# A transformer layer over 16 batches: the end of a batch and the residual input kept in DRAM, one input buffer, six score stacks, every load issued by SyncE

## The chip, the cores and the metric

The kernel runs on one core of a Trainium2 chip. That core has five engines that follow their own instruction streams and wait for each other through semaphores: TensorE (PE in the profile; PEld is its weight load), VectorE (DVE), ScalarE (ACT), GpSimd (POOL) and SyncE (SP), which here only issues DMAs. SBUF is the on-chip memory of 128 partitions, PSUM the accumulators (eight banks of 128 x 512 floats here), DRAM the large memory outside. The metric is the device time of one execution in microseconds (us); lower is better.

## The reference

The input is `x` of 16 batches x 512 x 512 floats. Four parts follow each other, batch by batch:

```python
x = L0(x, A_grid, B_grid, dt)                      # a finite-difference step on each 512x512 field, then max(., 0)
# L1: transformer layer, 16 heads of 32, mask and a dense bias (16 heads x 512 x 512 per batch)
x  = _ln(x) * (1.0 + scale) + shift                # scale, shift from the step's embedding
q, k, v = x @ Wq + bq, x @ Wk + bk, x @ Wv + bv
scores = einsum('bhqd,bhkd->bhqk', q / sqrt(32), k) + attention_bias
probs  = softmax(where(src_mask, -inf, scores))
x = x + (einsum('bhqk,bhkd->bhqd', probs, v) merged @ Wo + bo)
h = _ln(x) * g2 + beta2
x = x + gelu2(h @ W1 + b1) @ W2 + b2               # 512 -> 2048 -> 512
# L2: adapter with one expert per batch, then a layer norm
y = up(expert(gelu(x @ down_W.T + down_b)) + emb) + x
y = (y - mean) * rsqrt(var + eps) * ln_gamma + ln_beta
# L3: each group of four columns turned in two planes by the angles theta, phi of the batch
out = [x0*ct + x1*st, -x0*st + x1*ct, x2*cp + x3*sp, -x2*sp + x3*cp]
```

All is float32; the products with weights are made as three products of a high and a low part, so each product of 128 x 512 by 512 costs 12 matmuls.

## The kernel before

`field_step` does L0 for all batches and leaves `x1` in DRAM; `prepare` makes the small tables; `layers` does the rest and takes most of the time. `layers` is a software pipeline written out by hand. It runs 17 passes `n` of 64 slots `s`. A slot is one step of attention: one block of 128 queries of one head (4 heads in a group, 4 groups, 4 query blocks). In every slot TensorE makes a block of scores (`score_block`, L935 and L936, three slots ahead), VectorE adds the bias and takes the row's extreme (`score_step`, L1115), ScalarE takes the exponential (`exp`, L733), TensorE turns the block (`turn_block`, L944), ScalarE copies it (`copy_turned`, L741), and each fourth slot TensorE multiplies it with V (`pv`, L965).

Into the slots of pass `n`, tables at the head of the file put the work of three batches: the attention of batch `n`; for batch `a = n - 1` the output projection (`O_AT`, slots 3 to 6), the turn of its normed result (slots 8, 9), the feed-forward (`FF1_AT`, `FF2_AT`, slots 11 to 44), the sum and its turn (slots 44, 46), the adapter (slots 48, 50) and its way up (`UP_AT`, slots 52, 53, 55, 56); for batch `c = n + 1` its load, norm, turn, first Q and K (slots 45, 47) and V (`V_AT`, slots 49, 51, 54, 58). Every engine walks through the same slots in the same order, so an instruction that waits holds all that stands behind it on its engine. A slot with neither a product with weights nor another long matmul is called a bare slot below: 57, 59 to 63 and 0 to 2 are bare.

What the change touches, as it was: the end of batch `a` (statistics, norm, gain `gamma`, offset `beta`, turn by the angles) stands in slots 52 to 62 of its own pass. VectorE makes statistics and norm, GpSimd multiplies by `gamma` (L696), adds `beta` (L654) and makes the four sine products (L703, L704), VectorE adds them up (L1216), and SyncE stores `tok` at slot 0 (L629). On GpSimd the mask of the next batch (`number_mask`, L554, slots 49, 53, 57, 61) stands between these. The input of a batch stays in one of two buffers `xin` until the output projection adds it (L1148). The scores of a head need its Q and K copied from 32 partitions to four groups of 32 (`stack`, one place per head of a group, four DMAs of 128 KB each); ScalarE issues these DMAs itself (`load_stack`, L776). Their landing is waited for by TensorE (L935), and by ScalarE before it writes the next group's parts (`q_hi`, L756). SyncE issues all other loads in the order of the slots: bias blocks (L511), weights in their two parts (L602), the input, the rows of scale and shift and the mask (slot 8).

Of the kernel before, what the change touches and what calls it, by code (L numbers as in the profile page):

```python
# [16 lines left out]
F32 = mybir.dt.float32  # L17
# [7 lines left out]
P = 128  # L25
# [4 lines left out]
TB = S // P  # L30
# [26 lines left out]
X_TURN_AT = (36, 38, 40, 42)  # L57
# [3 lines left out]
BO_AT, B2_AT, UP_B_AT = (43, 44, 50, 51), (13, 15, 17, 19), (45, 46, 47, 48)  # L61
ROTATE_AT = (57, 59, 61, 62)
# [376 lines left out]
def layers(nc, keep, prepare_with, x1, mask, bias, ada_rows, split_w, expert_T, Wq, bq, Wk, bk, Wv, bv, Wo, bo, W1, b1, W2, b2, g2, beta2,  # L439
# [3 lines left out]
    with ExitStack() as ctx:  # L443
# [13 lines left out]
        xin = [sb(f"xin{u}", [P, TB, D]) for u in range(2)]  # L457
# [3 lines left out]
        stats, agg, fence = sb("stats", [P, TB, 6]), sb("agg", [P, TB, 2]), sb("fence", [P, 8])  # L461
        var, rstd = sb("var", [P, TB]), sb("rstd", [P, TB])
# [3 lines left out]
        stack = sb("stack", [P, HG, 2, S], F32R)  # L466
# [9 lines left out]
        x_in, ada_in, mask_in, sel_in, out_done = (sem(n) for n in ("x_in", "ada_in", "mask_in", "sel_in", "out_done"))  # L476
        raw_in, bias_in, stack_in = ([sem(f"{n}{u}") for u in range(count)] for n, count in (("raw_in", RAWS), ("bias_in", PAIRS), ("stack_in", HG)))
# [15 lines left out]
        normed, gained, affine, sined, out_ready = (sem(n) for n in ("normed", "gained", "affine", "sined", "out_ready"))  # L493
# [6 lines left out]

        def load_x(sp, b):
            sp.dma_start(xin[b % 2][:], rows_of(x1, b)).then_inc(x_in, 16)
# [37 lines left out]
        def variance(v, link, src, q, ready):  # L540
# [4 lines left out]
            link(v.bn_aggr(agg[:, q, :], stats[:, q, :]))  # L545
            v.tensor_scalar(var[:, q:q + 1], agg[:, q, 1:2], EPS, None, ALU.add).then_inc(ready, 1)  # L546
# [19 lines left out]
        def early_statistics(link, v):  # L566
            v.wait_ge(x_in, 16)
            for q in range(TB):
                variance(v, link, xin[0], q, var_x)
# [3 lines left out]
        with nc.Block() as block:  # L573

            @block.sync
            def _(sp):
                def load_ada(b):
# [29 lines left out]
                store_split(-3)  # L607
                for slot in (-2, -1):
                    store_split(slot)
                    load_split(slot)  # L610
                for n in range(B + 1):
                    a, c = n - 1, n + 1
                    for s in range(SLOTS):
                        t = SLOTS * n + s
                        if s % 2 and t + 7 < BLOCKS:
# [723 lines left out]
```

## Time and profile before

| what | us |
|---|---|
| time before, median of 3 runs | 4931.61 (4925.1 to 4934.63) |
| the profiled execution's own time | 4909.39 |
| its span from first to last instruction | 4907.6 |
| TensorE busy | 4241.5 (86%) |
| VectorE busy | 2707.0 (55%) |
| ScalarE busy | 2027.9 (41%) |
| GpSimd busy | 914.3 (19%) |

Busy times overlap, so they don't add up. TensorE's busy time holds stretches at the lower of its two clocks (1.2 in place of 2.4 GHz; the mean granted clock is 0.934), in which the same matmul takes longer. A row of the timeline gives the start, the busy time, the engine, the line and, in square brackets, how long the engine sat idle before and what ended that. Issuing a DMA is not counted as busy.

### The profile page before, as it was taken

How to read it: one execution, taken by the hardware profiler on the slowest of the kernel's cores; microseconds unless marked ns; L12 is line 12 of the kernel's file. 1: busy time of each engine (PE TensorE's matmuls, PEld its weight loads, DVE VectorE, ACT ScalarE, POOL GpSimd, SP SyncE). 2: the span in 40 equal slices, each digit the busy share in tenths (PEclk: the TensorE clock that was granted, in tenths of full speed). 3: DMA queues.
4: the chain of work that ended last, by engine and by line, in shares of the span. 5: the costliest groups of instructions: out<-in, count | busy, mean ns of one | idle time of the engine just before them, and what ended most of it. 6: DMA issues, size and time to landing. Idle time of an engine off the chain costs nothing.

```text
span 4907.6 us, 71478 instructions
## 1 busy us (share of the span) xinstructions
PE 4241.5 (86%) x25720; PEld 3084.0 (63%) x25720; DVE 2707.0 (55%) x5272; ACT 2027.9 (41%) x4312; POOL 914.3 (19%) x909
## 2 busy tenths in 40 slices
PE   6993789798988979798988989898989989897977
PEld 3442557575766757575766757575767667575755
DVE  8993445554555555555555555555555555555454
ACT  0002555444444444444444544444444444444431
POOL 0002023303021121303030121203030211213032
PEclk9996999898999989898989989898989999898988
DMA  3225768565656666565756667565767566665633
GB/s 119 104 96 155 209 211 262 173 214 172 215 167 215 198 198 213 172 217 159 239 172 201 190 203 215 176 205 166 232 177 216 166 216 199 199 214 161 212 120 102
DMA packets 399002, 914.07 MB, mean 186 GB/s; under 512 B 46000, under 2 KB 67296, under 8 KB 398656
## 3 DMA queue, kind: packets, MB, share of 16 engines
q1 hardware_dynamic: 315968, 757.39, 47.7%
q10 hardware_dynamic: 82176, 151.06, 12.3%
q8 instruction: 212, 3.47, 0.3%
q14 instruction: 134, 1.10, 0.1%
q0 software_dynamic: 512, 1.05, 0.1%
HBM read 715.94 MB, written 58.79 MB: 158 GB/s over the span
## 4 chain that ended last, share of the span: by engine, by line
PE 61%; DMA 10%; DVE 6%; POOL 5%; ACT 4%; ACTq 3%; issue 3%; SPq 0%; DVEq 0%; POOLq 0%
PE bank L874 41%; DMA stack<-parts 9%; PE bank L944 6%; PE bank L935 4%; PE bank L965 4%; PE bank L936 3%; ACTq L776 3%; ACT probT L741 2%; PE bank L897 1%; POOL res L703 1%; POOL tok L654 1%; PE bank L951 1%; POOL tok L696 1%; DVE prob L1115 1%; DVE stats L542 1%
## 5 line engine op out<-in xcount | busy, mean ns | idle before, releaser
L741 ACT ACTIVATE probT<-bank 128x512 f32<-128x512 f32 x1024 | 607.7, 593 | 1536.7 <-PE bank L944 1532.5
L1115 DVE CUSTOM_DVE_ANT_0 prob<-bank,prob 128x512 f32<-128x512 f32 x1024 | 704.6, 688 | 920.3 <-PE bank L936 904.5
L733 ACT ACTIVATE prob<-prob,low 128x512 f32<-128x512 f32 x1024 | 733.7, 717 | 444.1 <-issue 225.0
L874 PE MATMUL bank<-zT,w 128*128 128x512 f32 x3072 | 798.5, 409 | 22.8 <-issue 19.6
L874 PE MATMUL bank<-w,gparts 128*128 128x512 f32 x3072 | 791.9, 407 | 11.7 <-DVE gparts L1172 11.1
L944 PE MATMUL bank<-ident,prob 128*128 128x128 f32 x4096 | 656.8, 285 | 137.5 <-ACT probT L741 125.1
L935 PE MATMUL bank<-stack 128*128 128x512 f32 x1024 | 521.4, 509 | 280.6 <-DMA stack<-parts 146.4
L944 PEld LDWEIGHTS bank<-ident,prob 128*128 128x128 f32 x4096 | 526.0, 147 | 326.2 <-ACT prob L733 128.1
L874 PEld LDWEIGHTS bank<-zT,w 128*128 128x128 f32 x3072 | 576.2, 190 | 165.2 <-issue 40.6
L874 PEld LDWEIGHTS bank<-w,gparts 128*128 128x128 f32 x3072 | 578.3, 191 | 136.7 <-issue 20.0
L651 POOL TENSOR_TENSOR rstd<-var,minus_half 128x1 f32<-128x1 f32 x192 | 123.3, 646 | 1811.8 <-DVE var L546 1811.7
L935 PEld LDWEIGHTS bank<-stack 128*128 128x128 f32 x1024 | 202.3, 198 | 378.3 <-issue 210.0
L936 PE MATMUL bank<-mask_add,mask_eye 128*128 128x512 bf16 x1024 | 422.7, 413 | 0.0
L874 PE MATMUL bank<-xT,w 128*128 128x512 f32 x1536 | 392.5, 404 | 8.8 <-DVE xT L1092 7.8
L1178 DVE TENSOR_SCALAR gel<-bank,b_col 128x512 f32<-128x512 f32 x256 | 192.2, 751 | 303.0 <-PE bank L874 297.1
L874 PEld LDWEIGHTS bank<-xT,w 128*128 128x128 f32 x1536 | 289.8, 190 | 74.5 <-issue 9.5
L654 POOL TENSOR_TENSOR xin<-xin,bo_row 128x512 f32<-128x512 f32 x64 | 93.9, 1486 | 1066.9 <-PE bank L897 1066.9
L874 PE MATMUL bank<-w,xT 128*128 128x512 f32 x768 | 229.0, 454 | 8.4 <-ACT V_last L785 8.4
L1172 DVE TENSOR_TENSOR gparts<-gel,gparts 128x512 fp32r<-128x512 f32 x256 | 191.9, 750 | 38.8 <-ACT gparts L844 38.5
L965 PE MATMUL bank<-probT,V_main 128*32 128x128 f32 x6144 | 210.1, 278 | 0.0
L936 PEld LDWEIGHTS bank<-mask_add,mask_eye 128*128 128x128 bf16 x1024 | 102.6, 100 | 170.1 <-issue 124.7
L874 PE MATMUL bank<-w,zT 128*128 128x512 f32 x768 | 199.9, 410 | 10.1 <-DVE zT L1138 9.9
(175 smaller groups left out, 5208.1 us busy)
## 6 DMA issues: line engine op xcount, KB each, us to landing
w<-split_w SPq DMA_DIRECT2D x720, 512.0 KB, 4.4
prob<-in_fside_Bx16xSxS SPq DMA_DIRECT2D x512, 512.0 KB, 3.8
stack<-parts ACTq DMA_DIRECT2D x1024, 128.0 KB, 6.5
split_w<-w SPq DMA_DIRECT2D x48, 512.0 KB, 3.6
field<-in_x SPq DMA_DIRECT2D x16, 1024.0 KB, 5.4
x<-total ACTq DMA_DIRECT2D x16, 1024.0 KB, 5.9
xin<-x SPq DMA_DIRECT2D x16, 1024.0 KB, 9.3
out<-tok SPq DMA_DIRECT2D x16, 1024.0 KB, 6.3
```

The source lines that it names most:

```text
L654: pool.tensor_tensor(dst, src, row[name][:], ALU.add).then_inc(done, 1)
L733: act.activation(prob[:, m % PROBS, :], prob[:, m % PROBS, :], ACT.Exp, bias=low[:, i:i + 1], scale=-1.0, accum_out=total[:, gg % 2, i:i + ...
L741: act.activation(probT[:, m % TURNED, :], turned[:], ACT.Copy).then_inc(turn_copied, 1)
L776: act.dma_start(stack[DH * quad:DH * (quad + 1), j, :, :].bitcast(F32), parts[DH * j:DH * (j + 1), q:q + step + 1:step, :].bitcast(F32)).t ...
L874: mm = te.matmul(dst, stat(hs, k), mov(hm, k), start=start and n == 0, stop=stop and n == count - 1)
L935: te.matmul(score[:], stack[:, j, 0, q * P:(q + 1) * P], stack[:, j, 1, :], start=True, stop=False)
L936: te.matmul(score[:], mask_eye[:], mask_add[:, q, :], start=False, stop=True).then_inc(score_full, 1)
L944: mm = te.transpose(turned[:, k * P:(k + 1) * P], prob[:, m % PROBS, k * P:(k + 1) * P], ident[:])
L965: mm = te.matmul(context[DH * j:DH * (j + 1), q * P:(q + 1) * P], held, probT[:, (HG * quad + j) % TURNED, k * P:(k + 1) * P], start=k == ...
L1115: v.tensor_tensor_reduce(prob[:, m % PROBS, :], score[:], prob[:, m % PROBS, :], -1.0, MIN_START, ALU.add, ALU.min, low[:, i:i + 1]).then_ ...
L1172: v.tensor_tensor(gparts[:, f % 2, 1, :], gel[:, 1, :], gparts[:, f % 2, 0, :].bitcast(F32), ALU.subtract).then_inc(g_lo, 1)
L1178: v.tensor_scalar(gel[:, 1, :], proj[:], col["b1"][:, f:f + 1], 0.5, ALU.add, ALU.mult).then_inc(f_wide, 1)
```

## The change

Five edits are made together.

1. The sum that goes into the last norm is stored (`kept_y`, slot 57), read back into `tok` in the next pass (slot 11) and finished there (`finish`: statistics, norm, rotation in slots 15 to 38, store at slot 39). Gain and offset move from GpSimd to two instructions of VectorE (`affine_norm`). Only the last batch is still finished in its own pass.
2. The residual input is stored (`kept_x`, slot 53) and read back into `tok` (slot 50) for the output projection; so one buffer `xin` is enough, and the next input is loaded at slot 1 in place of slot 8, and normed in slots 12 to 28 by two VectorE instructions per block in place of three.
3. `stack` has six places in place of four.
4. SyncE issues the stack loads, at the slots of `STACK_AT`, written out per head.
5. The last store goes in four pieces.

```diff
-STACK_AT = (9, 10, 9, 9)
+STACK_AT = ((49, 50, 57, 58), (10, 10, 10, 11), (20, 21, 25, 26), (34, 35, 41, 42))
+STACKS = 6
-LOAD_X_AT, STATS_AT, ADAPT_AT, EXPERT_AT = 8, 18, 26, 20
+LOAD_X_AT, LOAD_Y_AT, EXPERT_AT = 1, 11, 20
+STATS_AT, ADAPT_AT, X_TURN_AT = (12, 14, 16, 20), (22, 24, 26, 28), (36, 38, 40, 42)
+Y_STATS_AT, AFFINE_AT, ROTATE_AT, STORE_AT = (15, 21, 23, 25), (27, 29, 34, 35), (30, 32, 36, 38), 39
-ROTATE_AT = (57, 59, 61, 62)
+KEEP_X_AT, X_BACK_AT, KEEP_Y_AT = 53, 50, 57
...
+                def load_stack(gg, j):
+                    place, _ = head_in(gg, j)
+                    h = HG * gg + j
+                    if h >= STACKS:
+                        sp.wait_ge(score_full, 16 * ((h - STACKS) // HG) + 12 + (h - STACKS) % HG + 1)
+                    sp.wait_ge(qk_hi, 2 * gg + 2)
+                    sp.wait_ge(qk_lo, 2 * gg + 2)
+                    for quad, (q, step) in enumerate(((0, 2), (1, 1), (0, 3), (1, 2))):
+                        sp.dma_start(stack[DH * quad:DH * (quad + 1), place, :, :].bitcast(F32),
+                                     parts[DH * j:DH * (j + 1), q:q + step + 1:step, :].bitcast(F32)).then_inc(stack_in[place], 16)
...
+                        if s == LOAD_Y_AT and n >= 2:
+                            sp.wait_ge(z_turned, KB * n)
+                            sp.wait_ge(y_kept, 16 * (n - 1))
+                            sp.dma_start(tok[:], rows_of(kept_y, n - 2)).then_inc(y_in, 16)
-                        if s == 0 and n >= 2:
+                        if s == STORE_AT and n >= 2:
                             sp.wait_ge(out_ready, 2 * TB * (n - 1))
                             sp.dma_start(rows_of(out, n - 2), tok[:]).then_inc(out_done, 16)
+                        if s == X_BACK_AT and n < B:
+                            if a >= 0:
+                                sp.wait_ge(y_biased, TB * n)
+                            sp.wait_ge(x_kept, 16 * c)
+                            sp.dma_start(tok[:], rows_of(kept_x, n)).then_inc(x_back, 16)
+                        if s == KEEP_X_AT and c < B:
+                            sp.wait_ge(xin_biased, TB * c + TB)
+                            sp.dma_start(rows_of(kept_x, c), xin[:]).then_inc(x_kept, 16)
+                        if s == KEEP_Y_AT and 1 <= n < B:
+                            sp.wait_ge(up_read, TB * n)
+                            sp.dma_start(rows_of(kept_y, a), res[:]).then_inc(y_kept, 16)
...
+                def affine_norm(dst, src, q, kind, gain, offset):
+                    link(v.scalar_tensor_tensor(dst[:, q, :], src[:, q, :], agg[kind][:, q, 0:1], gain[:], ALU.subtract, ALU.mult))
+                    return v.scalar_tensor_tensor(dst[:, q, :], dst[:, q, :], rstd[kind][:, q, :], offset[:], ALU.mult, ALU.add)
...
+                def finish(b, s):
+                    for q in range(TB):
+                        if s == Y_STATS_AT[q]:
+                            if q == 0:
+                                v.wait_ge(y_in, 16 * (b + 1))
+                            variance(v, link, tok, q, "y", var_y)
+                        if s == AFFINE_AT[q]:
+                            gain_offset(b, q, tok)
                         if s == ROTATE_AT[q]:
+                            rotate(b, q)
```

On GpSimd, from the adapter's way up in one pass to the roots of the next pass's first norm, the kernel before has these rows (the first part of them):

```order
L651 TENSOR_TENSOR rstd<-var,minus_half 128x1 x2
L696 TENSOR_TENSOR tok<-tok,gamma_row 128x512
L654 TENSOR_TENSOR tok<-tok,beta_row 128x512
L703 TENSOR_SCALAR res<-tok,scal 128x128
L704 TENSOR_SCALAR res<-tok,scal 128x128
L703 TENSOR_SCALAR res<-tok,scal 128x128
L704 TENSOR_SCALAR res<-tok,scal 128x128
L554 TENSOR_SCALAR mask_add<-mask 128x512
```

and the changed kernel has, at the same place, whole:

```order
L709 TENSOR_TENSOR xin<-xin,bo_row 128x512 x2
L709 TENSOR_TENSOR res<-tok,up_b_row 128x512 x4
L562 TENSOR_SCALAR mask_add<-mask 128x512
L709 TENSOR_TENSOR xin<-xin,bo_row 128x512 x2
L562 TENSOR_SCALAR mask_add<-mask 128x512 x3
L696 TENSOR_TENSOR rstd_z<-var_z,minus_half 128x1 x4
```

The roots of the last norm, gain, offset and sine products are gone from between the masks; the sine products now stand in the middle of the pass.

On SyncE, from slot 49 of a pass to the output projection of the next, the kernel before has only bias blocks, weights and the store of the result (its stack loads stand on ScalarE):

```order
L511 DMA prob<-in_fside_Bx16xSxS 128x2x512 x5
L602 DMA w<-split_w 128x1024 x4
L511 DMA prob<-in_fside_Bx16xSxS 128x2x512 x3
L629 DMA out<-tok 128x4x512
L511 DMA prob<-in_fside_Bx16xSxS 128x2x512 x3
L602 DMA w<-split_w 128x1024 x4
```

The changed kernel has at that place, from slot 53 on (the rows of L593 are one stack load of four DMAs):

```order
L670 DMA kept_x<-xin 128x4x512
L519 DMA prob<-in_fside_Bx16xSxS 128x2x512
L593 DMA stack<-parts 32x2x512
L593 DMA stack<-parts 32x1024
L593 DMA stack<-parts 32x2x512 x2
L519 DMA prob<-in_fside_Bx16xSxS 128x2x512
L673 DMA kept_y<-res 128x4x512
L593 DMA stack<-parts 32x2x512
L593 DMA stack<-parts 32x1024
L593 DMA stack<-parts 32x2x512 x2
L621 DMA w<-split_w 128x1024 x4
L519 DMA prob<-in_fside_Bx16xSxS 128x2x512 x4
```

Between the bias block of slot 57 and that of slot 59 there stood four weight loads; now 1 MB of `kept_y` and one stack load stand there too, ahead of the weights. The stack loads of the group's third and fourth heads are now issued at slots 57 and 58.

On VectorE, in the middle of the feed-forward, the changed kernel has in slots 26 and 27 (L1233, L1224 and L1230 are the feed-forward's own, L1166 the score step):

```order
L1233 SCALAR_TENSOR_TENSOR gel<-gel 128x512
L1115 SCALAR_TENSOR_TENSOR xin<-xin,agg_x,scale_row 128x512
L1116 SCALAR_TENSOR_TENSOR xin<-xin,rstd_x,shift_row 128x512
L1166 ISA prob,low<-bank,prob 128x512
L1166 ISA low 128x1
L1224 TENSOR_TENSOR gparts<-gel,gparts 128x512
L1230 TENSOR_SCALAR gel<-bank,b_col 128x512
L1115 SCALAR_TENSOR_TENSOR tok<-tok,agg_y,gamma_row 128x512
L1116 SCALAR_TENSOR_TENSOR tok<-tok,rstd_y,beta_row 128x512
```

The two instructions on `tok` belong to the batch before and stood in no slot of the feed-forward earlier; the two on `xin` were three.

## Rows read from the trace of the kernel before

**Rows 1.** The page: shares of the chain that ended last, by engine.
```profile
PE 61%; DMA 10%; DVE 6%; POOL 5%; ACT 4%; ACTq 3%; issue 3%; SPq 0%; DVEq 0%; POOLq 0%
```

**Rows 2.** The stores at slot 0 (L629): count, ns, first and last start in us.
```profile
L629 SPq DMA_DIRECT2D out<-tok x15: 384/469/1715, 939.8 to 4735.7; - x15
```

**Rows 3.** A pass: length; busy PE, PEld, DVE, ACT, POOL; TensorE clock, DMA share, GB/s.
```profile
1210.90:1482.10 271.20, 240.50 (x1554) 181.77 (x1552) 146.11 (x313) 122.85 (x265) 53.33 (x53) 0.94 0.64 196
```

**Rows 4.** Timeline of TensorE: two first products of the feed-forward, two slots apart.
```profile
2404.18 3.15 PE L874 MATMUL bank<-zT,w 128*128 128x512 f32 x12
...
2411.54 3.15 PE L874 MATMUL bank<-zT,w 128*128 128x512 f32 x12
```

**Rows 5.** Timeline of TensorE, slot 54 of one pass to slot 3 of the next.
```profile
2536.54 3.14 PE L874 MATMUL bank<-w,xT 128*128 128x512 f32 x12
...
2552.44 0.79 PE L935 MATMUL bank<-stack 128*128 128x512 f32 x1 [6.17 <-DVE low L1115]
...
2553.13 5.47 PE L874 MATMUL bank<-w,xT 128*128 128x512 f32 x12
...
2588.57 3.03 PE L874 MATMUL bank<-w,zT 128*128 128x512 f32 x12 [0.51 <-DVE zT L1138]
```

**Rows 6.** Timeline of VectorE in slot 57.
```profile
2551.23 0.55 DVE L1074 TENSOR_SCALAR tok<-res,agg,rstd 128x512 f32<-128x512 f32 x1 [5.40 <-POOL rstd L651]
```

**Rows 7.** Timeline of GpSimd: two adds of 128 x 512 and a sine product.
```profile
2389.57 1.81 POOL L654 TENSOR_TENSOR res<-res,b_row 128x512 f32<-128x512 f32 x1
...
2559.15 1.27 POOL L654 TENSOR_TENSOR tok<-tok,beta_row 128x512 f32<-128x512 f32 x1
2560.53 0.90 POOL L703 TENSOR_SCALAR res<-tok,scal 128x128 f32<-128x128 f32 x1
```

**Rows 8.** Timeline of ScalarE, slots 45 and 62.
```profile
2509.68 0.63 ACT L756 ACTIVATE parts<-wide 128x512 fp32r<-128x512 f32 x1 [6.90 <-DMA stack<-parts]
...
2565.45 1.92 ACTq L776 DMA_DIRECT2D stack<-parts  x3
```

**Rows 9.** Timeline of TensorE, slots 47 and 48.
```profile
2511.64 0.63 PE L944 MATMUL bank<-ident,prob 128*128 128x128 f32 x4 [1.15 <-ACT probT L741]
...
2514.78 1.09 PE L951 MATMUL bank<-ident,scales 128*128 128x128 f32 x4 [2.05 <-ACT probT L741]
2515.52 1.20 PE L874 MATMUL bank<-zT,down_hi 128*128 128x512 f32 x2
...
2520.74 0.60 PE L944 MATMUL bank<-ident,prob 128*128 128x128 f32 x4
```

**Rows 10.** Timeline of VectorE in the feed-forward.
```profile
2390.16 1.76 DVE L1172 TENSOR_TENSOR gparts<-gel,gparts 128x512 fp32r<-128x512 f32 x1
...
2405.26 0.69 DVE L1172 TENSOR_TENSOR gparts<-gel,gparts 128x512 fp32r<-128x512 f32 x1
2407.37 0.75 DVE L1178 TENSOR_SCALAR gel<-bank,b_col 128x512 f32<-128x512 f32 x1 [1.42 <-PE bank L874]
2408.28 0.69 DVE L1115 CUSTOM_DVE_ANT_0 prob<-bank,prob 128x512 f32<-128x512 f32 x1 [0.15 <-PE bank L936]
2408.96 0.69 DVE L1181 SCALAR_TENSOR_TENSOR gel<-gel 128x512 f32<-128x512 f32 x1
```

**Rows 11.** Timeline of TensorE, slot 13.
```profile
2354.49 0.47 PE L935 MATMUL bank<-stack 128*128 128x512 f32 x1 [1.65 <-DMA stack<-parts]
```

**Rows 12.** Timeline of TensorE in the first pass: bare slots without waits for loads.
```profile
547.54 0.50 PE L935 MATMUL bank<-stack 128*128 128x512 f32 x1 [0.35 <-DVE low L1115]
...
554.43 0.50 PE L935 MATMUL bank<-stack 128*128 128x512 f32 x1 [0.35 <-DVE low L1115]
```

**Rows 13.** Stretches of 3 us: columns as in Rows 3.
```profile
2340.00:2343.00 3.00, 3.00 (x19) 2.29 (x21) 0.42 (x1) 1.59 (x4) 0.00 (x0) 1.00 1.00 376
...
2568.00:2571.00 3.00, 1.63 (x22) 0.87 (x15) 0.00 (x0) 1.42 (x5) 0.00 (x0) 0.50 1.05 280
```

**Rows 14.** Two bias loads (L511) issued at 2560.6 and 2567.2: us to landing.
```profile
DMA to landing us min/median/max: 10.8/12.3/13.9
```

More of the change, by code:

```diff
@@ L437, in _, with layers @@
                 mm.then_inc(picked, 1)
-def layers(nc, keep, prepare_with, x1, mask, bias, ada_rows, split_w, expert_T, Wq, bq, Wk, bk, Wv, bv, Wo, bo, W1, b1, W2, b2, g2, beta2,
+def layers(nc, keep, prepare_with, x1, mask, bias, ada_rows, split_w, kept_x, kept_y, expert_T, Wq, bq, Wk, bk, Wv, bv, Wo, bo, W1, b1, W2, b2, g2, beta2,
            down_b, up_b, gamma, beta, out):
@@ L456, in layers @@
         sel_T = sb("sel_T", [A, A])
-        xin = [sb(f"xin{u}", [P, TB, D]) for u in range(2)]
+        xin = sb("xin", [P, TB, D])
         tok, res = sb("tok", [P, TB, D]), sb("res", [P, TB, D])
@@ L607, in _ @@
                 store_split(-3)
+                for j in range(HG):
+                    load_stack(0, j)
                 for slot in (-2, -1):
@@ L614, in _ @@
                         t = SLOTS * n + s
+                        for j in range(HG):
+                            for g in range(1, G) if n < B else ():
+                                if s == STACK_AT[g][j]:
+                                    load_stack(G * n + g, j)
+                            if s == STACK_AT[0][j] and c < B:
+                                load_stack(G * c, j)
                         if s % 2 and t + 7 < BLOCKS:
@@ L658, in _ @@
                 for q in range(TB):
-                    root(var_x, rstd_x, q + 1, q)
+                    root("x", var_x, rstd_x, q + 1, q)
                 split_lo(-3)
@@ L751, in q_hi @@
                     if c == 0 and gg:
-                        for j in range(HG):
-                            act.wait_ge(stack_in[j], 64 * gg)
+                        for place, landed in (head_in(gg - 1, j) for j in range(HG)):
+                            act.wait_ge(stack_in[place], landed)
                     act.wait_ge(qk_read, 2 * gg + c + 1)
@@ L792, in _ @@
                     q_hi(0, 0, c)
-                for j in range(HG):
-                    load_stack(0, j)
                 for q in range(TB):
@@ L1272, in program @@
     split_w = nc.dram_tensor("split_w", [len(FRESH), P, 2 * D], F32).ap()
+    kept_x, kept_y = (nc.dram_tensor(name, [B, S, D], F32).ap() for name in ("kept_x", "kept_y"))
     field_step(nc, x, A_grid, B_grid, dt, slope_blocks, curve_blocks, edge_rows, edge_coefs, x1)
@@ L1281, in program @@
                                                          expert_b, emb, freqs, lane, identity, ada_rows)
-        layers(nc, keep, prepare_with, x1, mask, bias, ada_rows, split_w, expert_T, Wq, bq, Wk, bk, Wv, bv, Wo, bo, W1, b1, W2, b2, g2, beta2,
+        layers(nc, keep, prepare_with, x1, mask, bias, ada_rows, split_w, kept_x, kept_y, expert_T, Wq, bq, Wk, bk, Wv, bv, Wo, bo, W1, b1, W2, b2, g2, beta2,
                down_b, up_b, gamma, beta, out)
```

167 lines of the change are left out of this document (88 added, 79 removed).

## The prediction

> **What bounds the kernel now.** I read the chain of waits first. TensorE has 61% of it, DMA 10%, GpSimd 5%, and ScalarE's issuing of DMAs 3% [rows 1]. So TensorE's products set the pace, and a fifth of the time lies in waits that other engines and loads end last. Then the length of a pass: the stores at slot 0 of the passes 2 to 16 run from 939.8 to 4735.7 us, 14 passes of 271.1 us [rows 2], and I take pass 1 for the same. In one such stretch TensorE is busy for 240.5 us and the 16 DMA engines for 0.64 of their time [rows 3]. 15 x 271.1 = 4067 of the 4907.6 us of the span, so the question is what one pass gives. TensorE's timeline of a pass tells where it waits. In slots 11 to 44 it hardly does: two first products of the feed-forward begin 7.36 us apart [rows 4], and that is filled with matmuls. The waits stand in four places: slot 57, slots 45 to 48, slot 13, and the stretch from the V product of slot 58 to the output projection of slot 3.
>
> **The change part by part, per pass.**
>
> *A, slot 57.* TensorE waits 6.17 us for VectorE's score step [rows 5]. VectorE in turn stood 5.40 us at the norm of the batch's end, waiting for a root on GpSimd [rows 6], which came behind gain, offset and sine products (1.27 us for an add of 128 x 512, 0.90 for one form of sine product [rows 7]). After the wait the V product runs at the lower clock and takes 5.47 us where the one of slot 54 took 3.14 [rows 5]. All of that work leaves slots 52 to 62, and what stays there on VectorE is one add per block. The wait goes: 6.17 + 2.33 = 8.5 us.
>
> *B, slots 45 to 48.* ScalarE stands 6.90 us at slot 45 until the last stack loads of the group have read the parts [rows 8], and all behind it is late: the copies of y's turn, then TensorE's waits of 1.15 and 2.05 us, then the down product at the lower clock, 2515.52 to 2520.74, that is 5.2 us for 12 matmuls that take 3.1 elsewhere [rows 9, 5]. Sum 5.3. Now the first two heads of the group go at slots 34 and 35 and the last at 42, some 12 us before slot 45. VectorE's own low parts of y (0.69 each [rows 10]) still follow the K product, and I leave 0.8 for that: 4.5 us.
>
> *C, slot 13.* TensorE waits 1.65 us for a stack load [rows 11] that was issued beside 1.75 MB of input, rows and mask (slot 8). Those now go at slot 1. But slots 10 and 11 now hold 16 issues on SyncE at some 0.64 us (1.92 for three on ScalarE [rows 8]), 10 us, ahead of a bias block and the return of `kept_y`. I take 1.5 us, between 2 and -2.
>
> *D, from the V product of slot 58 to the output projection.* That takes 2553.13 + 5.47 = 2558.60 to 2588.57, 30.0 us [rows 5], for eight bare slots and two parts of slots. Part of it is ScalarE issuing (about 2.5 us per head [rows 8], three heads there), part the stack loads landing. Four bare slots of the first pass without a wait for loads take 554.43 - 547.54 = 6.9 us, 1.72 each [rows 12]; 9.3 such slots are 16 us. That would be a gain of 14. It is not free, since the DMA engines are full there: 280 GB/s at a share of 1.05 [rows 13]. From slot 57 on the queue of SyncE now holds one stack load (0.52 MB), a bias block (0.52), `kept_y` (1.05), the second stack load (0.52), four weights (2.10) and the bias block of slot 59 (0.52): 5.2 MB, begun some 3 us before the end of the V product. At 280 GB/s that takes 18.7 us; with the weights at the 376 GB/s of a stretch of pure loads [rows 13], 17.2. The last block so lands 14 to 16 us after the V product. In the kernel before, such a block took 10.8 to 13.9 us from issue to landing at this place [rows 14], which from an issue at +4 gives 15 to 18; I take 16.5. It is wanted by the score step of slot 63, at 1 + 4.3 x 1.72 = 8.5 us. So TensorE waits 8 us there; four slots remain (6.9), and the lower clock after the wait (0.50 [rows 13]) costs some 2.5 more: 26.5 us in place of 30. Gain 3.5, between -6 (all lands 9 us later) and 14 (nothing waits).
>
> *E, slots 12 to 38.* VectorE gets four statistics, eight gain-and-offset instructions and eight rotations, and loses four of the twelve norm instructions of the input. In a pair of slots its own work is 0.75 + 4 x 0.69 + 0.16 = 3.7 us, with the score step twice [rows 10]. The heaviest pairs (slots 26 and 27, 28 and 29) get four instructions of two SBUF operands, 2.8 us more at 0.69: 6.5 of 7.36. The products hide it. What it costs without that cover: an add on GpSimd beside it held a low part for 1.76 in place of 0.69 us [rows 10, 7]. The sine products are now in slots 27 to 38. I take -0.5, between 0 and -21 (a rival below).
>
> ScalarE is rid of 64 issues a pass, 41 us; where TensorE sets the pace they cost nothing, and where they cost they are in B and D. The Trainium skill ("DMA: Bandwidth & Descriptors", Issuing engines are not separate DMA queues) says that issuing from several engines saves only issue time on a sequencer, usually small beside the transfer; here the trace differs on "small", with 0.64 us an issue for a transfer of 128 KB, and by the page alone B and D would get only their waits for landings.
>
> `kept_x` (slots 53 and 50) adds 2 MB a pass, and the store goes from slot 0 to slot 39. The engines' mean share is 0.64 [rows 3], and the instructions that wait for these three stand five slots or more behind them, so 0; without that cover each costs 3.7 us, 1.05 MB at 280 GB/s.
>
> Sum: 8.5 + 4.5 + 1.5 + 3.5 - 0.5 = 17.5 us a pass, 15 passes 262. The first pass has stack issues on ScalarE too but no end of a batch: 8. In the last pass gain and offset leave GpSimd (eight adds at 1.27, 10.2 us) for four more VectorE instructions (2.8): 7.5. Together 278. The profiled execution took 4909.4 us, 22 less than the median of the runs shown; 4931.6 - 278 = 4653.6, forecast 4650. What is late next is the bias block of slot 59, and after it TensorE's products.
>
> **The rivals.**
>
> *The end of the pass runs free.* Loads and stores together go faster than 280 GB/s, or the bias blocks slip past them; then D gives 14, a pass 28, and the time is 4931.6 - 15 x 28 - 15.5 = 4496. For it: 376 GB/s with loads alone [rows 13]. Against: the blocks that took 10.8 us and more [rows 14].
>
> *The one queue holds more than it frees.* Stack loads had a queue of their own; now they stand in line behind `kept_y` and weights, and 5.2 MB drain later than reckoned. C falls to 0 and D to -6: 8.5 + 4.5 - 6 - 0.5 = 6.5 a pass, 4931.6 - 97.5 - 15.5 = 4819.
>
> *VectorE becomes the bound in slots 12 to 38, and the kernel gets slower.* Each operand pair read from SBUF can be held by a GpSimd instruction, at 1.07 us a time (1.76 - 0.69 [rows 10]). The heaviest pairs have 0.9 us left. Per pass 16 sine products and four adds stand there. From 17 holds that reach TensorE the gain is gone; with all 20, -21.4 in place of -0.5, a pass is 3.4 us longer: 4931.6 + 51 - 15.5 = 4967. Against: beside the sine products of slots 52 to 62 VectorE's instructions are short in the timeline, and in most pairs 2 us and more are free. The Trainium skill ("SBUF — State Buffer", SBUF: two separate sides) has this as a rule: VectorE with two SBUF inputs and GpSimd share a pair of ports, and whoever starts first keeps it for the whole instruction; that the low part took 1.76 us beside an add agrees. By the rule alone, with half a sine product lost each time (0.45), 16 of them cost 7 us a pass and the time would be 4650 + 15 x 7 = 4755.
>
> That the change does not do what it says is not among them: the order of the instructions shows the moved work in its new slots.
>
> **How the numbers follow.** The forecast 4650 gets 0.60, with its own range 4580 to 4730 (D from 0 to 7, C and E within 2). The free end gets 0.18, the one queue 0.12, VectorE 0.07, no change 0.03. Two in ten outside: 4510 cuts about half of the free end, 4790 most of the queue's case and VectorE's. This kernel's measurement can tell 0.2%, 10 us, from no change; faster by more is the first three cases, 0.90, same 0.03, slower 0.07.
>
> **What would show it.** A right: no wait over 2 us before the scores of slot 60, and a V product of 3.1 us in slot 58. B: ScalarE's wait at L756's place gone, a down product near 3 us. D: VectorE or TensorE waiting in slots 62 to 64 for the bias tile `prob` that SyncE loads, 24 to 28 us from V to output projection, DMA share near 1 there. E: feed-forward pairs still 7.4 us apart. A pass of 253 to 254 us. Wrong: pairs above 8 us, or the projection more than 30 us behind V, or less than 18.

## The result, and the profile after

The changed kernel takes 4537.5 us (median of 4 runs, 4527.6 to 4539.8), the kernel before, run beside it, 4932.0 (4925.1 to 4934.6): a ratio of 0.920, 95% interval 0.918 to 0.922. The forecast was 4650 us with a range of 4510 to 4790. The direction and the range held, but 394 us went where 278 were reckoned; the time lies between the forecast and the rival "the end of the pass runs free" (4496), below the range 4580 to 4730 that the forecast's own mechanism was given.

The profiled execution took 4539.8 us with a span of 4538.0, 369.6 us below the profiled one of before. The other 25 us are the choice of execution: that of before was 22 us under its median, that of after is 2 over. So the working has to explain 369.6 us, and it had 278.

The page after, the chain that ended last by engine (to be read beside [rows 1]):

```profile
PE 76%; DMA 4%; SPq 3%; DVE 3%; ACT 2%; issue 2%; POOL 1%; POOLq 0%; DVEq 0%; ACTq 0%
```

TensorE went from 61% to 76%, DMA from 10 to 4, GpSimd from 5 to 1. SPq was 0% and is 3%: SyncE's issuing, which now holds the stack loads. One pass of after, in the columns of [rows 3]:

```profile
2110.00:2359.47 249.47, 235.32 (x1560) 179.00 (x1559) 144.49 (x314) 121.62 (x267) 43.95 (x45) 0.97 0.74 231
```

The pass is 249.5 us long, and TensorE is idle for 14 of them where it was idle for 31; the DMA share rose from 0.64 to 0.74. The expert's product stands once in each of the passes 1 to 16 (two matmuls). Its line in the kernel before and in the changed kernel, with first and last start:

```profile
L1007 PE MATMUL bank<-gel,sel_T x32: 592/592/697, 889.5 to 4870.6; 128*128 128x512 f32 x32
```

```profile
L1044 PE MATMUL bank<-gel,sel_T x32: 592/592/697, 863.1 to 4506.0; 128*128 128x512 f32 x32
```

So 26 us are won before pass 1 reaches slot 50, 338 from there to the last of these products, and 5 behind it.

For every kernel of this study I took the starts of the 1024 score matmuls (one per slot, L935 before, L972 after), and from them the mean length of each slot over the passes 2 to 13. A slot's length here runs from the start of its scores to the start of the next ones, so a wait ahead of the scores of slot 58 counts in slot 57. Summed by place, in us per pass (the first column of numbers is the whole pass):

```
kernel            pass    56-58  59 to 3  45-48  11-16     8    20    the other slots
before           273.0     16.8     32.7   22.4   30.5   3.1   4.6   163.0
after            249.2      8.1     28.5   15.9   27.7   2.4   3.6   163.0
keep_y_late      245.3      8.1     25.5   15.9   26.9   2.4   3.6   162.9
both_late        240.9      8.1     21.3   15.9   26.7   2.4   3.6   162.9
both_61          242.2      8.1     21.8   15.9   27.6   2.4   3.6   162.9
act_issue        255.3      8.1     29.7   15.9   31.9   2.4   3.6   163.7
four_places      262.8      8.1     33.9   20.5   31.5   2.4   3.6   162.9
four_small_store 260.0      8.1     33.6   17.8   31.6   2.4   3.6   162.9
four_act         271.4      8.1     35.3   24.3   34.4   2.4   3.6   163.4
before_sync      263.8     16.7     30.7   17.0   28.7   3.1   4.6   162.9
before_affine    268.5     12.1     32.5   22.2   30.8   3.1   4.6   163.2
before_both      259.3     12.6     30.9   16.6   28.5   3.1   4.6   163.1
affine_heap      253.5      8.1     28.2   15.9   27.2   2.4   3.6   168.1
```

That is the map of the change: 23.8 us a pass, all of it in six places; all the other slots together are the same to 0.1 us.

Slots 56 to 58, TensorE after (beside [rows 5]):

```profile
2627.12 0.50 PE L972 MATMUL bank<-stack 128*128 128x512 f32 x1
...
2627.50 3.15 PE L910 MATMUL bank<-w,xT 128*128 128x512 f32 x12
```

No wait ahead of the scores, and the V product takes 3.15 us. Slots 45 to 48, ScalarE at the line of L756 (now L807), and TensorE's down product (beside [rows 8, 9]):

```profile
2342.15 0.62 ACT L807 ACTIVATE parts<-wide 128x512 fp32r<-128x512 f32 x1
```

```profile
2349.96 0.63 PE L988 MATMUL bank<-ident,scales 128*128 128x128 f32 x4 [0.31 <-ACT probT L792]
2350.34 0.71 PE L910 MATMUL bank<-zT,down_hi 128*128 128x512 f32 x2
...
2352.99 0.39 PE L910 MATMUL bank<-zT,down_lo 128*128 128x512 f32 x1
```

The 6.90 us of ScalarE are gone, and the product takes 3.0 us (2350.34 to 2353.38). The end of the pass: TensorE, VectorE, and the landing of the bias block that SyncE issued at 2637.5:

```profile
2645.73 0.80 PE L972 MATMUL bank<-stack 128*128 128x512 f32 x1 [5.47 <-DVE low L1166]
...
2656.20 2.12 PE L910 MATMUL bank<-w,zT 128*128 128x512 f32 x8 [0.24 <-issue]
```

```profile
2644.98 0.69 DVE L1166 CUSTOM_DVE_ANT_0 prob<-bank,prob 128x512 f32<-128x512 f32 x1 [5.30 <-DMA prob<-in_fside_Bx16xSxS]
```

```profile
DMA to landing us min/median/max: 7.4/7.4/7.4
```

The wait stands where it was forecast, for the tile that was named, in the score step of slot 63. It is 5.5 us long, not 8; in 12 of 14 passes VectorE waits 4.8 to 6.0 us there, in two 3.0 and 3.2. From the V product's end (2630.65) to the output projection pass 25.6 us. The stretch from that end to the landing, and three stretches after it, columns as in [rows 3]:

```profile
2630.65:2645.00 14.35, 7.09 (x66) 4.51 (x64) 4.73 (x13) 8.64 (x20) 1.86 (x1) 0.96 1.03 357
...
2645.00:2648.00 3.00, 2.10 (x6) 1.20 (x6) 1.37 (x4) 0.13 (x1) 0.00 (x0) 0.50 0.55 201
2648.00:2651.00 3.00, 2.39 (x9) 1.74 (x10) 0.39 (x1) 2.43 (x6) 0.00 (x0) 0.50 0.00 0
2651.00:2654.00 3.00, 3.00 (x37) 1.89 (x36) 0.74 (x3) 0.63 (x2) 0.00 (x0) 0.50 0.39 134
```

The DMA engines are full until the block has landed (share 1.03, beside [rows 13]). TensorE's granted clock falls to 0.50 during its wait and stays there until 2654.1, some 8 us behind the wait.

### The profile page after: what moved, and what is told of

Its sections match the earlier page's. It is cut to its first block, busy times and chain, and to the rows that moved or that the text cites. A ratio compares the mean times of both kernels' runs of the same rounds, so it can differ in the third digit from the quotient of the medians.

```text
span 4538.0 us, 71444 instructions
## 1 busy us (share of the span) xinstructions
PE 4140.4 (91%) x25720; PEld 3028.7 (67%) x25720; DVE 2664.4 (59%) x5272; ACT 2010.5 (44%) x4312; POOL 763.8 (17%) x781
## 4 chain that ended last, share of the span: by engine, by line
PE 76%; DMA 4%; SPq 3%; DVE 3%; ACT 2%; issue 2%; POOL 1%; POOLq 0%; DVEq 0%; ACTq 0%
PE bank L910 48%; PE bank L981 9%; PE bank L972 5%; PE bank L1002 5%; PE bank L973 4%; DMA prob<-in_fside_Bx16xSxS 3%; SPq L593 2%; PE bank L933 2%; ACT probT L792 1%; PE bank L1051 1%; PE bank L988 1%; DVE prob L1166 1%; SPq L621 0%; DVE zT L1212 0%; DMA raw<-in_L_cond_Wv 0%
## 5 line engine op out<-in xcount | busy, mean ns | idle before, releaser
L1166 DVE CUSTOM_DVE_ANT_0 prob<-bank,prob 128x512 f32<-128x512 f32 x1024 | 704.9, 688 | 778.1 <-PE bank L973 677.5
L910 PE MATMUL bank<-zT,w 128*128 128x512 f32 x3072 | 818.3, 416 | 22.1 <-issue 18.9
L910 PE MATMUL bank<-w,gparts 128*128 128x512 f32 x3072 | 781.1, 403 | 1.5 <-DVE gparts L1224 1.0
L981 PE MATMUL bank<-ident,prob 128*128 128x128 f32 x4096 | 636.2, 279 | 84.5 <-ACT probT L792 72.1
L910 PEld LDWEIGHTS bank<-zT,w 128*128 128x128 f32 x3072 | 590.3, 194 | 169.8 <-issue 39.8
L981 PEld LDWEIGHTS bank<-ident,prob 128*128 128x128 f32 x4096 | 510.2, 143 | 266.1 <-issue 109.5
L972 PE MATMUL bank<-stack 128*128 128x512 f32 x1024 | 511.8, 500 | 121.6 <-DVE low L1166 115.5
L973 PE MATMUL bank<-mask_add,mask_eye 128*128 128x512 bf16 x1024 | 410.6, 401 | 0.0
L1230 DVE TENSOR_SCALAR gel<-bank,b_col 128x512 f32<-128x512 f32 x256 | 192.1, 751 | 312.5 <-PE bank L910 307.9
L972 PEld LDWEIGHTS bank<-stack 128*128 128x128 f32 x1024 | 198.9, 194 | 201.6 <-DVE low L1166 138.6
L705 POOL TENSOR_SCALAR raw<-tok,scal 128x128 f32<-128x128 f32 x128 | 124.4, 972 | 566.3 <-DVE tok L1116 566.3
L1224 DVE TENSOR_TENSOR gparts<-gel,gparts 128x512 fp32r<-128x512 f32 x256 | 199.8, 780 | 10.2 <-ACT gparts L883 10.2
L910 PE MATMUL bank<-w,xT 128*128 128x512 f32 x768 | 200.5, 410 | 0.0
L784 ACT ACTIVATION_READ_ACCUMULATOR prob<-prob,low 128x1 f32 x1024 | 197.2, 193 | 0.0
```

The costliest lines, as they stand in the source:

```text
L705: pool.tensor_scalar(crossed[:, :, 2 * h], quads[:, :, 2 * h + 1], sine, None, ALU.mult).then_inc(sined, 1)
L784: act.activation(prob[:, m % PROBS, :], prob[:, m % PROBS, :], ACT.Exp, bias=low[:, i:i + 1], scale=-1.0, accum_out=total[:, gg % 2, i:i + ...
L910: mm = te.matmul(dst, stat(hs, k), mov(hm, k), start=start and n == 0, stop=stop and n == count - 1)
L972: te.matmul(score[:], stack[:, place, 0, q * P:(q + 1) * P], stack[:, place, 1, :], start=True, stop=False)
L973: te.matmul(score[:], mask_eye[:], mask_add[:, q, :], start=False, stop=True).then_inc(score_full, 1)
L981: mm = te.transpose(turned[:, k * P:(k + 1) * P], prob[:, m % PROBS, k * P:(k + 1) * P], ident[:])
```

## The experiments

The theory for the places was: A is the queue on GpSimd, B and C are late landings of stack loads, D is the order of SyncE's queue, E is hidden. The rivals stand with each run.

**The queue at the end of the pass.** `keep_y_late`:

```diff
-KEEP_X_AT, X_BACK_AT, KEEP_Y_AT = 53, 50, 57
+KEEP_X_AT, X_BACK_AT, KEEP_Y_AT = 53, 50, 62
```

> The changed kernel with kept_y stored at slot 62 in place of 57, behind the bias block of slot 59. Theory (the queue): in slot 63 of the changed kernel TensorE waits 3.1 us for that bias block, which stands behind 1.05 MB of kept_y; at 385 GB/s that is 2.7 us. So the wait falls to about 0.4 us, a pass from 249.3 to about 246, and the time from 4537 to about 4490. Rival (pace): slots 59 to 2 are held by the steps of the scores and by the lower clock, not by the landing; then the wait only moves to another instruction and the time stays within 10 us of 4537.

Measured: 4485.8 us, ratio to the kernel before 0.911 (0.910 to 0.913). A pass is 245.3 us, near the 246 forecast, but not by the forecast's way. The wait did not fall to 0.4: the 3.1 us were read in one of the two short passes. VectorE's wait is 4.9 us in the mean of the passes 1 to 14 of the changed kernel, and 3.0 here (1.3 to 4.5), as in this pass:

```profile
2365.97 0.69 DVE L1166 CUSTOM_DVE_ANT_0 prob<-bank,prob 128x512 f32<-128x512 f32 x1 [4.15 <-DMA prob<-in_fside_Bx16xSxS]
...
DMA to landing us min/median/max: 9.3/9.3/9.3
```

The block, issued at 2356.5, still stands behind the weights of slot 58. So the queue does set this place: 3.1 of the 3.9 us a pass are won at the end of the pass, with the lower clock behind the wait. The other 0.8 are won in slot 11, which a later section comes back to.

`both_late` and `both_61` move those four weight loads as well:

```diff
                             load_bias(sp, (t + 7) // 2)
+                        if s == 59:            # both_61: s == 61, load_split(t - 3)
+                            load_split(t - 1)
...
-                        load_split(t)
+                        if s != 58:
+                            load_split(t)
```

> As keep_y_late (kept_y at slot 62), and the four weight loads of slot 58 moved behind the bias block of slot 59. With kept_y late alone TensorE still waits 4.3 us in slot 63 for that block, which lands 9.4 us after its issue, behind 2.1 MB of weights and a stack load. Theory (the queue): without the 2.1 MB ahead (5.5 us at 385 GB/s) the wait goes, and with it the stretch at the lower clock behind it: 4 to 6 us a pass, 4486 - 15 x 5 = 4411. The bias block of slot 61 then stands behind the weights and is about as late as it is wanted. Rival (the wait moves on): that next block, or the weights at the output projection, is waited for instead, and no more than 1 us a pass is won: 4471 or above.

> As both_late, but the four weight loads of slot 58 stand behind the bias block of slot 61. Theory (the queue): both bias blocks are in time, the weights still land some 10 us ahead of the output projection: 4411, or up to 15 us less than both_late if there the block of slot 61 was late. Rival (the wait moves on): the weights are late at the output projection, and the time is above that of both_late.

Measured: `both_late` 4421.3 us, 0.897 (0.895 to 0.898); `both_61` 4436.3, 0.900 (0.898 to 0.901). In `both_late` the block of slot 59 lands after 3.8 us, TensorE's waits there are those for the score steps alone, and the granted clock stays at 1.00:

```profile
2338.71 0.49 PE L975 MATMUL bank<-stack 128*128 128x512 f32 x1 [0.36 <-DVE low L1169]
...
2340.23 0.50 PE L975 MATMUL bank<-stack 128*128 128x512 f32 x1 [0.36 <-DVE low L1169]
...
2347.97 3.04 PE L913 MATMUL bank<-w,zT 128*128 128x512 f32 x12 [0.51 <-DVE zT L1192]
```

```profile
DMA to landing us min/median/max: 3.8/3.8/3.8
```

```profile
2330.00:2345.00 15.00, 10.97 (x115) 7.32 (x114) 6.82 (x18) 11.83 (x27) 1.85 (x1) 1.00 0.99 328
```

From the end of the V product (2330.26) to the projection are 17.7 us, near the 16 of [rows 12]. Waiting until slot 61 gives nothing more and costs 1.3 us a pass: 0.9 in slot 3 and 0.9 in slot 11, less 0.4 at the end of the pass. It is not the weights that are late in slot 3, as the rival had it: VectorE waits 3.1 to 4.6 us there for a bias block that now stands behind weights and `kept_y`. `both_late` beats both kernels of this case: 116 us under the changed one.

**Who issues, and how many places.** `act_issue` moves `load_stack` back into ScalarE's program, at the slots of the changed table; `four_places` keeps SyncE and has:

```diff
-STACK_AT = ((49, 50, 57, 58), (10, 10, 10, 11), (20, 21, 25, 26), (34, 35, 41, 42))
-STACKS = 6
+STACK_AT = ((57, 58, 59, 60), (10, 11, 12, 13), (25, 26, 27, 28), (41, 42, 43, 44))
+STACKS = 4
```

`four_act` does both. `before_sync` moves `load_stack` of the kernel before from ScalarE to SyncE, at its own slots.

> The changed kernel with the stack loads issued by ScalarE again, in the slots that the changed kernel has for SyncE; six places as changed. Theory (landing): what was late in slots 11 to 16 and 45 to 48 was the landing, so these stay as in the changed kernel; ScalarE's issuing costs only where no product covers it: 10.5 us ahead of the first score and 2 x 2.5 us in the bare slots 57 and 58. 4537 + 10.5 + 15 x 5 = 4622. Rival (issuing): the 41 us of issues a pass were what made the copies late in slots 45 to 48 and 11 to 16 as well, 9 us a pass more: 4757.

> The changed kernel with four stack places in place of six, issued by SyncE at the slots of the kernel before (57 to 60, 10 to 13, 25 to 28, 41 to 44). Theory (landing): the waits in slots 45 to 48 (6.4 us a pass) and in slots 12 to 15 (up to 4 us) come back, since the parts are read as late as before: 4537 + 15 x 10 = 4687. Rival (issuing): SyncE's issuing alone took them away, so no more than 1 us a pass comes back: 4552 at most.

> The changed kernel with four stack places, issued by ScalarE at the slots of the kernel before: edits 1, 2 and 5 alone. Theory (landing sets slots 45 to 48 and 12 to 15, issuing sets slot 60): the waits in these places and at the end of the pass are as in the kernel before, and only the 8 us of slots 57 and 58 and 1.7 us of slots 8 and 20 stay won: a pass 273.0 - 9.7 = 263.3, 4537 + 10 + 15 x 14 = 4757. Rival (the two edits add up): 13.6 us a pass of the four places and 6.1 of ScalarE's issues: 4537 + 10 + 15 x 19.7 = 4843.

> The kernel before with its stack loads issued by SyncE at the same slots, four places; nothing else changed. Theory (landing): ScalarE gets rid of 64 issues a pass, but the parts are read as late as before, so slots 45 to 48 keep 4.6 of their 6.5 us and slots 12 to 15 all, and at the end of the pass the loads stand in line behind bias blocks and weights; 10 us ahead of the first score and about 0.5 us a pass are won: 4915. Rival (issuing): the 41 us of issues were what held the copies, and slots 45 to 48, 12 to 15 and 59 to 63 win together over 8 us a pass: 4800 or below.

Measured: `act_issue` 4652.0 us, 0.944 (0.943 to 0.946). Slots 45 to 48 stay won, as the theory had it. A pass is 6.1 us longer, and the price sits where the issues stand close together, above all in slots 11 to 16 (4.2 us), which the theory had expected to stay as well. ScalarE there:

```profile
2506.57 8.07 ACTq L809 DMA_DIRECT2D stack<-parts  x12
...
2514.68 0.72 ACT L765 ACTIVATE prob<-prob,low 128x512 f32<-128x512 f32 x1 [7.58 <-issue]
```

`four_places` 4749.5, 0.964 (0.963 to 0.966): 13.6 us a pass where 10 were expected; slots 45 to 48 give back 4.6, 11 to 16 give back 3.8, and 5.3 come at the end of the pass, where TensorE waits for stack loads again and which the theory had left out.

`four_act` 4868.6, 0.987 (0.985 to 0.989): 26 us above the rival's 4843, 112 above the theory's 4757. `before_sync` 4782.8, 0.970 (0.967 to 0.973): the rival's side. There my theory falls: by a change of the issuing engine alone, at the same slots and with four places, slots 45 to 48 win 5.3 of their 6.5 us. ScalarE's wait at slot 45 and the landing of the sixteen loads ahead of it, in this order `before_sync`, `four_places`, `four_act`:

```profile
2711.97 0.63 ACT L771 ACTIVATE parts<-wide 128x512 fp32r<-128x512 f32 x1 [1.30 <-DMA stack<-parts]
...
DMA to landing us min/median/max: 3.2/4.5/5.3
```

```profile
2709.11 0.63 ACT L807 ACTIVATE parts<-wide 128x512 fp32r<-128x512 f32 x1 [5.28 <-DMA stack<-parts]
...
DMA to landing us min/median/max: 5.5/6.7/9.2
```

```profile
2772.72 0.63 ACT L788 ACTIVATE parts<-wide 128x512 fp32r<-128x512 f32 x1 [9.12 <-DMA stack<-parts]
...
DMA to landing us min/median/max: 5.0/8.0/10.9
```

These are single passes, and that of `before_sync` is among its shortest: in the mean of the passes 2 to 13 the wait is 3.2, 5.9 and 9.3 us, and 7.3 in the kernel before. It was the landing that ScalarE waited for, in every one of them; but the landing depends on the issuer and on what else is under way. Over the whole run the median of a stack load is 6.5 us in the kernel before, 4.3 in `before_sync`, 5.6 in `four_places`, 7.7 in `four_act`, 6.1 in `act_issue`, 3.9 after.

From the kernel before to `before_sync` the wait at slot 45 shrinks by 4.0 us in the mean, and two things share that about equally: the last of the sixteen issues ends 2.0 us earlier, and the load that it starts takes 6.9 us to land in place of 9.3. So issuing and landing, theory and rival, are both in it.

The Trainium skill ("DMA: Bandwidth & Descriptors", Issuing engines are not separate DMA queues) has it that other issuers bring no bandwidth, only issue time, usually little beside the transfer. That the second issuer brings nothing here the runs agree with: one issuer less won 9.2 us a pass. The shorter landing is not in that sentence.

The difference between `before_sync` and `four_places` I put down to the transfers that edits 1 and 2 add, the 1 MB store of slot 39 first. `four_small_store` stores only the first quarter of each result but the last:

```diff
-                            sp.dma_start(rows_of(out, n - 2), tok[:]).then_inc(out_done, 16)
+                            sp.dma_start(out[n - 2, 0:P, :], tok[:, 0, :]).then_inc(out_done, 16)
```

> four_places with only the first quarter of each result stored at slot 39 (256 KB in place of 1 MB), the last batch whole; three quarters of the other results are left out. In four_places ScalarE waits 5.28 us at slot 45 for stack loads that take 5.5 to 9.2 us to land, in before_sync 1.30 us for loads of 3.2 to 5.3 us, issued in the same slots by the same engine. Theory (the transfers that edits 1 and 2 add delay the landing): 768 KB less ahead of these loads are 2.0 us at 385 GB/s; the wait falls to about 3 us, slots 45 to 48 win about 2 us a pass, span 4751.6 - 30 = 4722. Rival (the order on SyncE and the weights do it): the wait stays above 4.8 us, span within 8 us of 4751.6.

Measured: a span of 4707.2 us (one execution), 44 below `four_places`; slots 45 to 48 win 2.6 us. The wait falls from 5.9 to 4.1 us in the mean of the passes 2 to 13; the row is that of the shortest:

```profile
2687.19 0.63 ACT L807 ACTIVATE parts<-wide 128x512 fp32r<-128x512 f32 x1 [2.34 <-DMA stack<-parts]
...
DMA to landing us min/median/max: 3.3/5.0/6.3
```

So the store ahead of the loads is more than half of what four places give back there (2.6 of 4.6 us). With six places, whose last loads go out 7.4 us earlier, ScalarE does not wait there at all.

**Slots 56 to 58.** `before_affine`, the kernel before with

```diff
-                            normalise(tok, res, q).then_inc(normed, 1)
+                            link(v.scalar_tensor_tensor(tok[:, q, :], res[:, q, :], agg[:, q, 0:1], row["gamma"][:], ALU.subtract, ALU.mult))
+                            v.scalar_tensor_tensor(tok[:, q, :], tok[:, q, :], rstd[:, q:q + 1], row["beta"][:], ALU.mult, ALU.add).then_inc(affine, 1)
```

and without the two GpSimd instructions.

> The kernel before with gain and offset of the last norm on VectorE (two instructions of two SBUF operands per block), the end of the batch still in slots 52 to 62 of its own pass; nothing else changed. Theory (GpSimd): the root waited behind eight adds and products of 1.27 us; with them gone the 5.40 us wait of VectorE in slot 57 and the lower clock after it go, about 8 us a pass: 4932 - 16 x 8 = 4804. Rival (the chain itself): sums, statistics, root and norm are too long for slots 52 to 57 whatever GpSimd does beside them, and VectorE gets 2.8 us more there; then the time is within 20 us of 4932.

Measured: 4848.8 us, 0.986 (0.984 to 0.989), between the two. VectorE's wait for the root falls from 5.40 to 1.10 us, TensorE's from 6.17 to 2.86:

```profile
2529.61 0.75 DVE L1206 SCALAR_TENSOR_TENSOR tok<-res,agg,gamma_row 128x512 f32<-128x512 f32 x1 [1.10 <-POOL rstd L651]
```

```profile
2531.81 0.51 PE L931 MATMUL bank<-stack 128*128 128x512 f32 x1 [2.86 <-DVE low L1111]
```

GpSimd's adds are 4.7 of the 8.7 us. What is left of TensorE's wait is VectorE's own work in these slots (sums, statistics, norm, turn) and the 1.10 us for a root that still stands behind a mask and sine products on GpSimd; the move out of these slots wins that too. Another order on GpSimd was not tried. `before_both` has this and `before_sync` together.

> The kernel before with both changes tried on it: stack loads issued by SyncE, and gain and offset on VectorE. No DRAM copies, four places, two input buffers. Theory (the places are independent): the 9.2 us a pass of before_sync and the 4.5 of before_affine add up, a pass of 259.3 us, 4929 - 10 - 15 x 13.7 - 4 = 4709. Rival (one wait hides the other): with slot 57 earlier, the stack loads and bias blocks of slots 58 to 63 are waited for longer, and half of the 4.5 us is given back there: 4745 or above.

Measured: 4708.9 us, 0.956 (0.953 to 0.959), a pass of 259.3: the two places add up. Without a copy in DRAM and without a place more, it has 217 of the 394 us.

**VectorE in the feed-forward.** `affine_heap`:

```diff
-..., AFFINE_AT, ... = ..., (27, 29, 34, 35), ...
+..., AFFINE_AT, ... = ..., (27, 27, 27, 27), ...
```

> The changed kernel with all eight gain-and-offset instructions of the last norm in slot 27 in place of slots 27, 29, 34 and 35: the cover of these instructions taken away. They take 0.75 us each, so VectorE has 6.0 us in a row there between two score steps. Theory (cover): a slot of the feed-forward leaves VectorE some 2.2 us beside its own work, so TensorE waits about 3.8 us before the scores that follow, in 15 passes: profiled span 4538 + 57 = 4595. Rival (GpSimd holds them): the sine products of the first blocks run beside the later ones, and six instructions held by up to 1.07 us each come on top: up to 4538 + 57 + 96 = 4691. Rival (elastic): two places for the parts of the feed-forward and the wait for the next product take it up, and the span stays within 10 us of 4538.

Measured: 4603.0 us, 0.935 (0.932 to 0.939), span 4603.3. The eight instructions hold the score step, and TensorE waits 3.62 us there:

```profile
2532.60 0.97 DVE L1115 SCALAR_TENSOR_TENSOR tok<-tok,agg_y,gamma_row 128x512 f32<-128x512 f32 x1
2533.61 0.86 DVE L1116 SCALAR_TENSOR_TENSOR tok<-tok,rstd_y,beta_row 128x512 f32<-128x512 f32 x1
2534.39 0.68 DVE L1166 CUSTOM_DVE_ANT_0 prob<-bank,prob 128x512 f32<-128x512 f32 x1
```

```profile
2535.13 0.51 PE L972 MATMUL bank<-stack 128*128 128x512 f32 x1 [3.62 <-DVE low L1166]
```

The slots there lose 5.1 us a pass, 3.9 of them at the place, 1.3 behind it, and 0.9 come back in other slots. That is the theory's side (4595). The instructions beside a sine product take up to 0.97 in place of 0.75 us; the rival's 1.07 us of hold each is not seen.

## Why the prediction was right, by its steps

Each step was sized too low or just met, by 6.3 us a pass together. The mechanism was right in where the time lies and too low in how much of it goes; the range held because it reached down almost to the free end. The pass of 253 to 254 us that was named came out at 249.2.

```
step, us a pass               forecast   measured
A  slots 56 to 58                 8.5        8.7
B  slots 45 to 48                 4.5        6.5
C  slots 11 to 16                 1.5        2.8
D  slots 59 to 3                  3.5        4.2
E  feed-forward, VectorE         -0.5        0.0
slots 8 and 20                      0        1.7
sum                              17.5       23.8
```

*A* held: the wait and the lower clock behind it are the two parts, 5.8 and 2.2 us of slots 57 and 58. The cause was half right: GpSimd's adds alone are 4.7.

*B* is the term that was most mis-sized. I read one pass, added TensorE's two longest waits and the slow product, and kept 0.8 us back. That pass of the kernel before also holds two waits for stack loads, and a turn at the lower clock:

```profile
2503.33 0.47 PE L935 MATMUL bank<-stack 128*128 128x512 f32 x1 [0.17 <-DMA stack<-parts]
...
2506.99 0.47 PE L935 MATMUL bank<-stack 128*128 128x512 f32 x1 [0.77 <-DMA stack<-parts]
```

Nothing of all that stayed. The cause, the wait for the landing, is shown by all runs with four places; that issuing from ScalarE itself made the loads go out and land later, the working did not have. Either cure takes most of B away: six places with ScalarE as the issuer all 6.5 us (`act_issue`), SyncE with four places 5.3 (`before_sync`).

*C* was reckoned with 16 issues on SyncE as a counterweight. They don't reach TensorE. What slots 12 to 14 win (4.1 us) is more than the wait of [rows 11], and slot 11 gives 1.4 back. Its product, before and after:

```profile
2347.96 3.03 PE L874 MATMUL bank<-zT,w 128*128 128x512 f32 x12 [1.13 <-issue]
```

```profile
2438.25 4.58 PE L910 MATMUL bank<-zT,w 128*128 128x512 f32 x12 [1.12 <-issue]
```

The idle time just ahead of it is the same in both, but after the change the granted clock falls to 0.50 during the product. So slot 11 takes either 5.1 us or 6.6: the longer one in none of the passes 2 to 13 of the kernel before, in 11 of these 12 passes after, in 5 of `keep_y_late`, 3 of `both_late`, 10 of `both_61`. What decides it no run shows; in `keep_y_late` it is 0.8 of the 3.9 us won.

*D* came out at 25.6 us from V product to projection, inside the 24 to 28 named, and in part by luck. The terms of the prediction (8.5, 8, 6.9 and 2.5) add up to 25.9, not to the 26.5 that it went on with, and its 17.2 us for the queue are 16.8 by its own two rates. Against these terms stand 9.6 us ahead of the wait, 5.5 of waiting and 10.5 behind it: the wait was shorter by 2.5 and the rest longer by 2.2. The block was issued 6.8 us behind the V product, not 4, and took 7.4 us, not 10.8 to 13.9, so it landed 14.2 us behind the V product, not 16.5: the queue's own sum had given 14 to 16, and I had leaned towards [rows 14]. Stores and loads together moved 357 GB/s, where 280 of [rows 13] were taken. Behind the wait the lower clock lasts some 8 us. That the end of a pass needs no more than 16 to 18 us, as the rival had it, `both_late` shows.

*E*: covered, as argued; slots 26 and 27 together still take 7.4 us. The low part of 1.76 us in [rows 10] was used as a price only. It was also a cost of the kernel before: TensorE waited for it in slot 20, ahead of the second product.

```profile
2392.07 2.97 PE L874 MATMUL bank<-w,gparts 128*128 128x512 f32 x12 [0.72 <-DVE gparts L1172]
```

After, GpSimd's add and with it the long low part stand in slot 17. It ends at 2469.45, and TensorE, which turns a block and multiplies it with V in that slot, comes to the product that needs it without a wait:

```profile
2467.68 1.77 DVE L1224 TENSOR_TENSOR gparts<-gel,gparts 128x512 fp32r<-128x512 f32 x1
```

```profile
2469.72 3.10 PE L910 MATMUL bank<-w,gparts 128*128 128x512 f32 x12
```

That is 1.0 us of the 1.7 not forecast. Slot 8's 0.7 are a shorter wait for the norm of `tok` (1.07 to 0.40 us).

*`kept_x` and the store at nothing* holds only with six places. In `four_act`, edits 1, 2 and 5 alone, slots 45 to 48 and 11 to 16 are 1.9 and 3.9 us longer than in the kernel before, and 60 us are all that is won. For the store in slots 45 to 48 `four_small_store` shows it; which transfer costs the 3.9 us no run shows.

*First and last pass*: 12.9 us, not 8, and 5.0 behind the last expert product, not 7.5. In the first, ScalarE's sixteen first issues stood ahead of its copies of V, and TensorE waited 8.41 us for these. Before and after:

```profile
456.55 10.55 ACTq L776 DMA_DIRECT2D stack<-parts  x16
...
467.95 7.97 PE L874 MATMUL bank<-w,xT 128*128 128x512 f32 x24 [8.41 <-ACT V_last L785]
```

```profile
454.06 11.40 PE L910 MATMUL bank<-w,xT 128*128 128x512 f32 x48
```

The rivals: the free end was wrong for this kernel and right for the order of loads that `both_late` has. The one queue does hold a block up: TensorE waits some 5 us a pass for it. VectorE is the bound only when its work is heaped.

## What to carry to other kernels

A queue of loads is a schedule: read for each load what lies ahead of it, and put ahead what is wanted first. Here moving 3 MB behind one block of 0.5 MB won 116 us without a byte less, about an eighth of it through the clock in slot 11.

A change's edits do not price one by one: edits 1, 2 and 5 won 60 us together, edit 4 won 146 on its own, and with edit 3, the six places, all five gave 394. And when a wait is priced from a trace, take the mean of its place over the passes, with the slow clock behind it, not the two longest rows of one pass.

## What the runs showed of the hardware

The same sixteen loads land later from ScalarE's queue than from SyncE's: their median is 6.8 us in slots 41 to 44 of `before` and 4.2 in those of `before_sync`, in the mean of the passes 2 to 13. The Trainium skill ("DMA: Bandwidth & Descriptors", Queues, rings and completion order) says that each DMA engine takes turns between the queues that have work; whether that is the reason no run here shows.

Where a sine product of GpSimd and VectorE's two-operand instructions run side by side, both take longer: VectorE's 0.97 (`affine_heap`) or 1.00 us (`after`) in place of 0.75, GpSimd's 1.29 in place of 0.86. Beside an add of 128 x 512 a low part takes 1.77 us in place of 0.69. The Trainium skill ("SBUF — State Buffer", SBUF: two separate sides) has the rule that VectorE and GpSimd share a pair of ports, and that whoever starts first keeps it for the whole instruction. The add agrees with that. Beside the sine products VectorE lost 0.25 us at most, and in `affine_heap` the two engines ran at the same time (VectorE from 2532.60 to 2534.47, GpSimd from 2532.12 to 2535.17).
